# Adjacency of a graph kernel's first half: prepared per four tiles in dense form on VectorE instead of per tile on TensorE

**Profiler page.** One profiled execution on the slowest core, in us unless ns is written; L12 is line 12 of the kernel. 1 busy time (PEld: TensorE's weight loads), 2 busy tenths in 40 slices (PEclk: granted clock), 3 DMA queues, 4 the chain that ended last, 5 costly groups with the idle time before them and its releaser, 6 DMA issues.

```text
span 2942.7 us, 74056 instructions
## 1 busy us (share of the span) xinstructions
PE 2735.9 (93%) x30424; PEld 2283.0 (78%) x30424; DVE 1913.0 (65%) x4010; ACT 865.3 (29%) x2429; POOL 729.1 (25%) x1069
## 2 busy tenths in 40 slices
PE   6999999999999999579999999999999999999998
PEld 4778788778888778467877887887787788788777
DVE  5888888888888888545545545554554554554465
ACT  2222222222222222223323323332332332333233
POOL 1222222333333333122122213212211220321221
PEclk9999999999999999889999999999999999999999
DMA  5000000001000000111001001101100100110100
GB/s 172 27 30 30 30 31 32 31 30 30 31 30 31 30 31 30 50 50 36 12 26 37 27 11 37 32 10 33 37 19 19 37 30 8 37 32 10 33 30 16
DMA packets 102612, 95.21 MB, mean 32 GB/s; under 512 B 61712, under 2 KB 63760, under 8 KB 102416
## 3 DMA queue, kind: packets, MB, share of 16 engines
q1 hardware_dynamic: 102416, 92.10, 10.2%
HBM read 58.48 MB, written 33.55 MB: 31 GB/s over the span
## 4 chain that ended last, share of the span: by engine, by line
PE 46%; DVE 6%; issue 3%; ACT 2%; SPq 1%; POOL 1%; DMA 0%; DVEq 0%; POOLq 0%
PE qs L1115 38%; PE qs L1146 4%; ACT E L980 2%; PE qs L1177 1%; PE qs L1156 1%; DVE Z L1095 1%; DVE sm L1021 1%; PE qs L1184 1%; DVE E L1075 1%; DVE Z L1090 1%; PE qs L1191 1%; DVE E L1079 0%; DVE E L1064 0%; DVE sm L1066 0%; ACT H L960 0%
## 5 line engine op out<-in xcount | busy, mean ns | idle before, releaser
L1115 PE MATMUL qs<-hi,T2h 128*128 128x512 f32 x1024 | 431.3, 421 | 14.2 <-DVE T2l L1018 14.2
L1115 PE MATMUL qs<-lo,T2h 128*128 128x512 f32 x1024 | 414.8, 405 | 0.0
L1115 PE MATMUL qs<-hi,T2l 128*128 128x512 f32 x1024 | 413.1, 403 | 0.0
L1018 DVE TENSOR_TENSOR T2l<-qs,T2h 128x512 fp32r<-128x512 f32 x320 | 212.3, 684 | 228.9 <-ACT T2h L956 135.9
L869 POOL TENSOR_SCALAR sm<-sm 128x1 f32<-128x1 f32 x128 | 29.9, 234 | 1282.7 <-DVE sm L1023 1282.7
L1115 PE MATMUL qs<-T2h,WQh 128*128 128x256 f32 x1024 | 292.8, 286 | 0.0
L1115 PE MATMUL qs<-T2l,WQh 128*128 128x256 f32 x1024 | 289.9, 283 | 0.0
L1115 PE MATMUL qs<-T2h,WQl 128*128 128x256 f32 x1024 | 289.8, 283 | 0.0
L1115 PEld LDWEIGHTS qs<-hi,T2h 128*128 128x128 f32 x1024 | 199.6, 195 | 64.9 <-DVE T2l L1018 16.9
L1115 PEld LDWEIGHTS qs<-hi,T2l 128*128 128x128 f32 x1024 | 199.7, 195 | 47.9
L1115 PEld LDWEIGHTS qs<-lo,T2h 128*128 128x128 f32 x1024 | 200.4, 196 | 40.7
(11 more groups left out here) (182 smaller groups left out, 6006.2 us busy)
## 6 DMA issues: line engine op xcount, KB each, us to landing
X<-in_x SPq DMA_DIRECT2D x64, 256.0 KB, 2.6
x<-R SPq DMA_DIRECT2D x64, 256.0 KB, 2.0
X<-x SPq DMA_DIRECT2D x64, 256.0 KB, 2.7
out<-Z SPq DMA_DIRECT2D x64, 256.0 KB, 2.2
AB<-in_adj SPq DMA_DIRECT2D x256, 8.0 KB, 1.5
A<-in_adj SPq DMA_DIRECT2D x128, 32.0 KB, 2.5
A<-in_adj SPq DMA_DIRECT2D x128, 16.0 KB, 1.9
E<-in_L_W1T SPq DMA_DIRECT2D x4, 512.0 KB, 8.0
```

The source lines that it names most:

```text
L1018: return dve.tensor_tensor(lo, ps, hi.bitcast(F32), ALU.subtract)
L1115: mm = pe.matmul(out, lhsT, rhs, start=i == 0, stop=i == len(terms) - 1)
```

**Timings so far.**

- time, median of 3 runs: 2944.71 us (2939.37 to 2948.69)
- the profiled execution: time, span: 2944.47 us, 2942.7 us
- busy share of the span: TensorE, VectorE, ScalarE, GpSimd: 93%, 65%, 29%, 25%
- granted clock of TensorE, mean: 0.977
- DMA, mean: 32 GB/s

**Computes.**

```python
# layer 0, hypergraph convolution (twice, with W1 and W2)
H  = (adj != 0)
w  = adj.reshape(N, -1)[:, :C]                 # the first row of adj
Dn = einsum('nce,ne->nc', H, w);  Dn = where(Dn > 0, 1/Dn, 0)
Be = H.sum(axis=1);               Be = where(Be > 0, 1/Be, 0)
m   = Be[:, :, None] * einsum('nce,nch->neh', H, x @ W.T)
out = Dn[:, :, None] * einsum('nce,neh->nch', H, m) + b
# h = layer_norm(relu(conv(x, W1, b1)));  y = conv(h, W2, b2) + x

# layer 1, pairwise attention
s = (x @ w) @ a
A = tanh((s_i + s_j) / 8) * 8;  A = where(A >= 0, A, 0.1 * A);  A = exp(A) * adj
A = A / A.sum(-1) * adj.sum(-1);  out = A @ x @ w
```

**Modification.** The adjacency of four tiles is loaded dense, as [128 partitions, 4 tiles, 64], three times: as it is (An), with its 32x32 blocks swapped (AB), and its first row on all partitions (WB). One VectorE transposition, which works within 32x32 blocks, gives the transposed matrices; counts, degrees and row sums are VectorE reductions along rows, for four tiles at once (h). TensorE forms S = H·B·H^T with eight 64x64 products for four tiles (S), ScalarE copies it out, and GpSimd copies each tile's part, with the row's inverse degree DIN, its half and G1 beside it, to the buffer in use (cur). S takes GT's place in the mixes; the inverse degree is multiplied in later, per row, where VectorE adds the bias after y1 and where it adds X after y2. There half of the equation is computed (DINH, b2 and v halved, epsilon/4 in the second layernorm), so that the doubling of X falls away. Other parts: s is spread by a transpose, the tanh and the sums of Fp work on dense 64x64 halves, the scaling s8 falls away, and ORDER is a new interleaving.

```diff
+            def load_adj(tile):
+                for g in range(2):
+                    for b in range(2):
+                        for c in range(CH):
+                            sp.dma_start(AB[g * C + b * C // 2:g * C + (b + 1) * C // 2, c, :].rearrange("p (a j) -> p a j", a=2),
+                                         adj_b[g, b, :, bass.ds(tile + c, 1), :, :].rearrange("i t a j -> i (t a) j")).then_inc(adj_in, 16)
+                sp.dma_start(An[:, :, :], adj_n[:, bass.ds(tile, CH), :]).then_inc(adj_in, 16)
+                for g in range(2):
+                    sp.dma_start(WB[halfs[g], :, :], adj_0[g, bass.ds(tile, CH), :].partition_broadcast(C)).then_inc(adj_in, 16)
...
-            "t2.2 z1.0 adjT.0+ t2e.1 inc.0+ rs2.0 y1.3 x1.0 cur.2 deg.0+ u.3 relu.3 s8.0 y2.1 g.0+ sb.0 t2e.2 st1.3 z1.1 "
...
+            "relu.3 y2.2 st1.3 rs1.3 gs.3 t3e.0 f.1 z1.2 t2.3 rs2.2 t3.1 t2e.3 x1.2 y3.0 z2.0 sb.2 t3e.1 y2.3 f.2 t3.2 h.0+ "
+            "S.0+ t3e.2 z1.3 y3.1 cur.0+ z2.1 rs3.0 tx.0+ txe.0+ y3.2 rs2.3 cur.1+ x1.3 tx.1+ z2.2 x2.0 y1.0+ rs3.1 u.0+ sb.3 "
+            "cur.2+ txe.1+ x2.1 f.3 relu.0+ tx.2+ st1.0+ txe.2+ y1.1+ rs1.0+ relu.1+ rs3.2 y1.2+ st1.1+ gs.0+ t3.3 t2.0+ u.1+ "
+            "x2.2 rs1.1+ t3e.3 gs.1+ t2e.0+ relu.2+ st1.2+ t2.1+ t2e.1+ rs1.2+ cur.3+ u.2+ y3.3 gs.2+ y2.0+ tx.3+ z2.3 t2.2+ "
+            "z1.0+ rs2.0+ y2.1+ x1.0+ rs3.3 txe.3+ x2.3 z1.1+ rs2.1+ sb.0+ t2e.2+ x1.1+ y1.3+ f.0+ sb.1+ u.3+ t3.0+")
...
# GpSimd
-            def cur(c, n):
-                alone(gt_sb, n[c])
-                pool.tensor_copy(ATc[:, c, :], ATn[:, c, :]).then_inc(adjT_cur, 1)
+            def cur(c, n, each):
+                alone(h_ok, each)
+                pool.wait_ge(S_sb, each)
+                pool.wait_ge(z2, n[c])
+                pool.tensor_copy(CU[:, c, :], NX[:, c, :]).then_inc(cur_ok, 1)
...
             def u(c, n):
-                pool.tensor_tensor(X[:, c, :], X[:, c, :], X[:, c, :], ALU.add).then_inc(twice_ok, 1)
...
# ScalarE
+            def evacuate_S(each, curs):
+                act.wait_ge(S_ps, each)
+                if curs:
+                    act.wait_ge(cur_ok, curs)
+                for g, half in enumerate(halfs):
+                    last = act.copy(NX[half, :, C:2 * C], ps[0][half, g, 0:CH * C].rearrange("p (c i) -> p c i", c=CH))
+                last.then_inc(S_sb, 1)
...
# VectorE (inc, g and g1 fall away)
+            def h(each, loaded, curs):
+                alone(adj_in, loaded)
+                if curs:
+                    dve.wait_ge(cur_ok, curs)
+                dve.transpose(NX[:, :, 0:C], AB[:, :, :]).then_inc(at_ok, 1)
+                dve.tensor_scalar(Hn[:, :, :], An[:, :, :], 0.0, None, ALU.not_equal).then_inc(hn_ok, 1)
+                alone(at_ok, each)
+                dve.tensor_scalar(HT[:, :, :], NX[:, :, 0:C], 0.0, None, ALU.not_equal).then_inc(ht_ok, 1)
+                dve.reduce_sum(NX[:, :, RSA], An[:, :, :], AX.X)
+                alone(ht_ok, each)
+                dve.reduce_sum(CNT[:, :], HT[:, :, :], AX.X).then_inc(cnt_ok, 1)
+                alone(cnt_ok, each)
+                dve.tensor_scalar(CNTM[:, :], CNT[:, :], 1.0, None, ALU.max).then_inc(cntm_ok, 1)
+                alone(cntm_ok, each)
+                dve.reciprocal(BINV[:, :], CNTM[:, :]).then_inc(binv_ok, 1)
+                alone(binv_ok, each)
+                dve.tensor_tensor(HB[:, :, :], HT[:, :, :], BINV[:, :].unsqueeze(2).to_broadcast([P, CH, C]), ALU.mult).then_inc(hb_ok, 1)
+                alone(hn_ok, each)
+                dve.reduce_sum(DEG[:, :], Hn[:, :, :], AX.X)
+                dve.tensor_tensor(WB[:, :, :], Hn[:, :, :], WB[:, :, :], ALU.mult).then_inc(hw_ok, 1)
+                alone(hw_ok, each)
+                dve.reduce_sum(DN[:, :], WB[:, :, :], AX.X).then_inc(dn_ok, 1)
...
+                dve.scalar_tensor_tensor(NX[:, :, DIN], DN[:, :], 0.0, DRC[:, :], ALU.is_gt, ALU.mult).then_inc(din_ok, 1)
+                alone(din_ok, each)
+                dve.tensor_scalar(NX[:, :, DINH], NX[:, :, DIN], 0.5, None, ALU.mult)
+                dve.tensor_tensor(NX[:, :, G1], NX[:, :, DIN], DEG[:, :], ALU.mult).then_inc(h_ok, 1)
...
-                dve.tensor_tensor(R[:, c, 0:D], psA[c][:, :], b1_all[:, 0:D], ALU.add).then_inc(b1_A, 1)
+                dve.scalar_tensor_tensor(R[:, c, 0:D], psA[c][:, :], cu(c, DIN), b1_all[:, 0:D], ALU.mult, ALU.add).then_inc(b1_A, 1)
...
-                dve.tensor_tensor(R[:, c, 0:D], psA[c][:, :], X[:, c, :], ALU.add).then_inc(z1, 1)
+                dve.scalar_tensor_tensor(R[:, c, 0:D], psA[c][:, :], cu(c, DINH), X[:, c, :], ALU.mult, ALU.add).then_inc(z1, 1)
...
# TensorE (adjT, deg and g1 fall away)
+            def adjacency(each, n):
+                alone(hb_ok, each)
+                pe.wait_ge(z2, n[0])
+                for c in range(CH):
+                    for g, half in enumerate(halfs):
+                        mm = pe.matmul(ps[0][half, g, c * C:(c + 1) * C], HT[half, c, :], HB[half, c, :], start=True, stop=True)
+                mm.then_inc(S_ps, 1)
...
             def tx(c, n, loaded):
-                alone(gt_sb, n[c])
+                alone(cur_ok, n[c])
                 pe.wait_ge(x_in[c], loaded)
                 pe.wait_ge(z2, n[c])
-                pe.wait_ge(g1_sb, n[c])
-                mix(c, X[:, c, :], GT[:, c, :], KD).then_inc(tx_ps, 1)
+                mix(c, X[:, c, :], cu(c, C, C), KD).then_inc(tx_ps, 1)
...
-                products(psA[c][:, 0:P], [(col(c, S).to_broadcast([P, P]), ident[:, :])]).then_inc(sb_ps, 1)
-
-            def t3(c, n, after):
-                pe.wait_ge(af_ok, n[c])
-                if after:
-                    pe.wait_ge(g1_sb, after[c])
-                products(psB[c][:, 3 * P:3 * P + 1], [(Fp[:, c, :], ones[:, 0:1])])
+                pe.transpose(psA[c][:, 0:P], col(c, S).to_broadcast([P, P]), ident[:, :]).then_inc(sb_ps, 1)
+
+            def t3(c, n):
+                alone(af_ok, n[c])
+                for g, half in enumerate(halfs):
+                    pe.matmul(ps[c][half, g, KD * C:KD * C + 1], Fp[half, c, :], ones[half, 0:1], start=True, stop=True)
                 mix(c, R[:, c, D:DH], Fp[:, c, :], KD).then_inc(t3_ps, 1)
```

More of the change, by code:

```diff
@@ L50, in hypergraph_and_pairwise @@
     x_rows = x.rearrange("(t g) c d -> t (g c) d", g=P // C)
-    adj_t = adj.rearrange("(t g) c e -> t g c e", g=P // C)
+    adj_n = adj.rearrange("(t g) c e -> (g c) t e", g=P // C)
+    adj_b = adj.rearrange("(t g) (a i) (b j) -> g b i t a j", g=P // C, a=2, b=2)
+    adj_0 = adj.rearrange("(t g) c e -> g c t e", g=P // C)[:, 0, :, :]
     with ExitStack() as ctx:
@@ L75, in hypergraph_and_pairwise @@
         mhalf = sb("mhalf", [P, 1])
[L76 to L83, removed]
+        An, AB, WB = (sb(name, [P, CH, C]) for name in ("An", "AB1", "WB"))
+        Hn = sb("Hn", [P, CH, C])
+        HT, HB = sb("HT", [P, CH, C]), sb("HB", [P, CH, C])
+        CNT, CNTM, BINV, DN, DMX, DRC, DEG = (sb(name, [P, CH]) for name in ("CNT", "CNTM", "BINV", "DN", "DMX", "DRC", "DEG"))
+        W_ = 2 * C + 4
+        NX, CU = sb("NX", [P, CH, W_]), sb("CU", [P, CH, W_])
+        DIN, DINH, G1, RSA = range(2 * C, 2 * C + 4)
+        Fp = sb("Fp", [P, CH, C])
         X = sb("X", [P, CH, D])
@@ L87, in hypergraph_and_pairwise @@
         sm = sb("sm", [P, CH, 40])
-        WCOL, CNT, CNTM, BINV, G1, VE, RS, S, S8, RI, CI = range(11)
-        MV, BN = 12, 14
+        VE, RS, S, RI, CI = range(5)
+        MV, BN = 6, 8
         def col(c, k, n=1):
@@ L94, in hypergraph_and_pairwise, with cu @@
         ps = [ctx.enter_context(nc.psum_tensor(f"ps{c}", [P, 2, D], F32)) for c in range(CH)]
+        halfs = (slice(0, C), slice(C, P))
+        def cu(c, k, n=1):
+            return CU[:, c, k:k + n]
         psA, psB = [ps[c][:, 0, :] for c in range(CH)], [ps[c][:, 1, :] for c in range(CH)]
@@ L101, in by_graph @@
             return W[:, c, 0:n * P].rearrange("p (k g j) -> p k g j", k=n, g=2)
[L103 removed]
+        consts_ok, ident0, b2_half = sem("consts_ok"), sem("ident0"), sem("b2_half")
         vec_in, split_hi, split_lo, v_ps, v_sb, wa_ps, wa_sb = map(sem, (
@@ L108, in hypergraph_and_pairwise @@
         later_in = sem("later_in")
-        adj_in = [sem(f"adj_in{c}") for c in range(CH)]
+        adj_in = sem("adj_in")
         x_in = [sem(f"x_in{c}") for c in range(CH)]
         x2_stored = [sem(f"x2_stored{c}") for c in range(CH)]
-        (adjT_ps, adjT_sb, inc_sb, cnt_ok, cntm_ok, binv_ok, hbh_ok, hb_sb, deg_ps, dmx_ok, drec_ok, dinv_ok,
-         gt_sb, g1_ps, g1_sb, adjT_cur, tx_ps, t1h, t1_sb, bias_ok, twice_ok, u_ok,
+        (at_ok, ht_ok, cnt_ok, cntm_ok, binv_ok, hb_ok, hn_ok, hw_ok, dn_ok, dmx_ok, drec_ok, din_ok, h_ok,
+         S_ps, S_sb, cur_ok, tx_ps, t1h, t1_sb, bias_ok, u_ok,
          r_psA, r_psB, b1_A, b1_B, r_sbA, r_sbB, bn1, mv1, ve1, rs1, rc_ok, g2_ok, t2_psA, t2hA, t2hB,
-         t2_sb, y2_ps, z1, bn2, mv2, ve2, rs2, x1_ok, s_ok, s8_ok, sb_ps, tanh_ok, lrelu_ok, exp_ok,
```

(139 more changed lines are left out.)

22 lines of the change are left out of this document (4 added, 18 removed), and 6 rows, old and new, of the table ORDER.

**After the run.** Run time went down by 2.4%.

| | before | after |
|---|---|---|
| time, median of 4 runs | 2942.04 us | 2869.96 us (2865.2 to 2878.59) |
| ratio, 95% interval | | 0.9758 (0.9725 to 0.9791) |
| the profiled execution's span | 2942.7 us | 2869.9 us |
| first product of the second half at | 1263.86 us | 1194.13 us |
| one iteration (four tiles), start to start | 73.25 us | 67.62 us |

What follows compares the result with a forecast made beforehand. The prediction took TensorE's queue to set the first half's pace. It summed 60 + 20 - 5 - 16, a little over 60 us saved after small gains, to 2882 us, range 2850 to 2920.

Steps and rivals of the forecast that it cites:

- the one that it named first: First half: TensorE, busy 243.66 of 250 us, sets the pace; whatever leaves its queue shortens the run almost one for one.
- Five products off TensorE: First half, each tile: A's transpose, degree rows, H·B·H^T's two halves and GT's column sum leave TensorE; 0.93 us, 60 us over 64 tiles.
- S, said to be 0.3 us for four tiles: First half, TensorE: eight added 64x64 products for four tiles cost some 0.3 us a group, 5 us in all.
- The wait for the copy of g1 ... goes as well: First half: TensorE's wait for VectorE's copy of g1, 18.6 us in all, goes; about 20 us saved.
- VectorE at 85% busy: First half: VectorE is busy 213.66 of 250 us; stated beside TensorE's 243.66, with no term in the sum.
- New waiting of 1 us in each group behind the chain on VectorE: First half: about 18 dependent VectorE operations ahead of S and tx.0 add 1 us for each of 16 groups, 16 us.
- The strongest way to slower: Chain h, S, ACT copy, POOL copy, tx.0 lies open every group, about 6 us each, 96 us; 2965 us, slower 0.03.
- Small gains: First half: smaller row sums of Fp and the broadcast of s by transpose give a few microseconds back.

**Why the prediction was right, and where its sum was not.**

The prediction gave 2882 us (2850 to 2920) for a kernel that took 2869.96 us against 2942.04, ratio 0.9758 (0.9725 to 0.9791). The main cause is the one that it named first: time left TensorE's queue, which had next to none to spare. With one long product a tile added to the changed kernel, which held TensorE for 0.90 us where the five removed products had held it for 0.84, the kernel took 2923.47 us (ratio 0.9925) and the first half was 47.2 us longer. TensorE's timeline says the same: in five iterations the loop became 28.19 us shorter, 20.71 of them time in TensorE's queue and 7.48 idle time, 66 and 24 us over sixteen iterations.

What the prediction did not have is VectorE's part. With scratch work added on VectorE, about as much as it had been relieved of, the kernel took 2918.91 us (ratio 0.9916) and the first half was 43.7 us longer. That is the price of the old load in the new ORDER; of the gain over the kernel before, waiting makes up only the 24 us above. With both added the kernel took 2970.47 us (ratio 1.0079), 96.4 us more in the first half: the two add up, and what is then left of the change is 26.7 us slower than the kernel before, some 9 us of it in the loop (73.80 instead of 73.25 us an iteration) and the rest at its ends.

Step by step:

- Five products off TensorE, said to be 0.93 us a tile, 60 us: right, a little large. From start to start they held 16.87 us in 20 tiles, 0.84 us each, 54 us over 64 tiles.
- S, said to be 0.3 us for four tiles, 5 us: too small. It holds 0.56 us (2.82 us in five groups), 9 us in all.
- "The wait for the copy of g1 ... goes as well", 20 us: the time went (idle time fell from 10.07 to 2.59 us in five iterations, 24 us over sixteen), but the reason was wrong, and that the amount fits is luck. With the kernel before changed only so that the copy of g1 stands elsewhere, the wait stayed, 17.1 us put down to Fp, and the kernel was slower (1.0045). TensorE waited for Fp's last step on VectorE, and the copy just ended 0.07 us later. In the changed kernel that wait came back, 19.7 us, when VectorE got as much work as before; so with the new ORDER a lighter VectorE is what keeps it away.
- VectorE at 85% busy was told as a fact and then left out of the sum, since TensorE was the busier. This is the step that failed. VectorE's work fell from 62.6 to 53.9 us an iteration, and putting it back to 61.5 costs 2.88 us an iteration, through two waits of 1.4 and 1.0 us.
- New waiting of 1 us in each group behind the chain on VectorE, 16 us: it did not occur. In the loop TensorE never waits for HB or CU. The strongest way to slower, with 6 us of that in each group and 2965 us, fell with it.
- "Small gains" of a few microseconds: mis-sized. The sums of Fp and the spread of s fell by 3.48 and 1.85 us in 20 tiles, 17 us over 64.
- The start was not in the sum. TensorE does 16.5 us less work in the first 75 us. S waits for all four tiles' adjacency (21.15 us), and the next product waits 13.05 us more for W1, whose load stands behind the 19 adjacency loads in the sync engine's program: it is issued at 22.04 us instead of 12.76. At the loop's rate the first half would have saved 90 us; it saved 69.7.

With the terms as measured the loop's sum is 54 - 9 + 17 + 24, and 4 more for the long products and the mixes with GT or CU: 90 us, of which the start and the end take 20. That the predicted sum came out only 12 us from the measured time is in part luck: the 16 us set aside for waiting on the new chain did not occur, and the 20 us that the ends took were not foreseen.

What stays open: the scratch work stood at one place of an ORDER laid out for a lighter VectorE, and elsewhere its price may differ. With the first adjacency loads issued from ScalarE's queue the kernel took 2875.82 us (0.9771), no gain: W1 was then loaded in time, but its conversion stood behind S in ScalarE's program, and S came at 28.06 us. Whether a start with W1's conversion ahead of S is shorter wasn't tried.

**What to carry to other kernels.**

Where one engine is busy all the time and a second at 85% feeds it in a fixed order, price both: time put on the first came through almost in full (0.79 of 0.90 us a tile), and time put on the second through the waits whose last step it sets (2.88 us for 7.6 us of work an iteration). A wait names what came last, so look at what ended just before it: a copy that ends 0.07 us behind the real cause is worth 0.07 us, not the wait of 1.03 us. A loop's gain per iteration holds for the loop alone; preparing four tiles at once must first be filled, and here the second group started 9.9 us later than before instead of 5.6 us earlier. A load comes late when many small ones are issued ahead of it in the same queue: here W1's was issued at 22.04 us instead of 12.76.

**What the runs showed of the hardware.**

A loop can grow too long for its instructions to stay at hand. Five more products per tile made TensorE pause for about 4.2 us at every turn of the first loop (55.2 us in 13 turns), with 122 instruction transfers (2.00 MB) in the first 1100 us where the changed kernel has 10 (0.16 MB); one long product in their place made none of it. The Trainium skill (Runtime: NRT & Kernel Launch, Instruction fetch mechanics) says that instructions are fetched in blocks of 16 KiB, that TensorE's buffer holds 128 KiB, and that a taken branch to code outside the current window of two blocks stalls for a fetch. The trace agrees on the blocks and the stall: the 112 additional transfers average 16 KB (1.84 MB / 112) and come with a pause at each branch back. How much the buffer holds no run here shows.

The same kernel's second half, whose instructions did not change, took 1622 us (2936.5 - 1314.49) where the changed kernel's takes 1676 us (2869.9 - 1194.13); in the other profiled executions it is 1667 to 1682 us. Windows from 1320 to 2860 us, of the changed kernel and of that run:

```profile
1320.00:2860.00 1540.00, 1449.35 (x16222) 1230.03 (x16221) 823.77 (x1434) 498.41 (x1575) 338.32 (x437) 0.98 0.09 25
```

```profile
1320.00:2860.00 1540.00, 1470.41 (x16938) 1247.38 (x16937) 849.89 (x1474) 513.47 (x1605) 356.54 (x456) 1.00 0.09 27
```

The granted clock is 1.00 instead of 0.98, and TensorE's waits put down to "issue" from 1320 to 2880 us are 25.9 us instead of 48.5. What differs is where the code lies; that this is the cause wasn't tried. A run that changes the number of instructions of one loop should be read stage by stage, since its total can hide 54 us of another stage.
